# Two graph and expert layers on one core: a smaller last routing group, a denser routing schedule, and parameter loads from another queue

## The edit

Half 3 is no longer one routing group but two, of tiles 0 to 7 and tiles 8 to 15. Each has its own `choose`, `ranks`, `place`, `gates`, its own 16 scatters, its own buffer in HBM and its own blocks: (2 x 8 x 128 + 8 x 255) // 256 = 15, so 30 blocks where 23 were. Beside the blocks of half 0 and half 2 the front takes one step per block; for half 1 `choose` goes from block 11 to 7 and `place` from 13 to 9; for half 3 they stand at 6 and 8 (first group) and 8 and 10 (second group). The first quarter of half 3 is combined within the last group's blocks. The first four row loads of halves 0 and 2 are issued ahead of the evacuation. The 14 parameter transfers are issued by GpSimd, after its constants. A third buffer is filled with zeros. The core of the diff is shown; elsewhere `g % 2`, `NBLK` and whole tiles become `BUF[g]`, `NBK[g]` and slices by `TILES[g]`.

```diff
     SL = 2 * P
-    NBLK = (2 * HW + E * (SL - 1)) // SL
+    GROUPS = [(0, 0, HT), (1, 0, HT), (2, 0, HT), (3, 0, HT // 2), (3, HT // 2, HT // 2)]
+    NG = len(GROUPS)
+    HALF_OF = [h for h, _, _ in GROUPS]
+    FIRST = [t0 for _, t0, _ in GROUPS]
+    TILES = [nt for _, _, nt in GROUPS]
+    NBK = [(2 * nt * P + E * (SL - 1)) // SL for nt in TILES]
+    BLK0 = [sum(NBK[:g]) for g in range(NG + 1)]
+    NBLK = max(NBK)
+    BUF = [0, 1, 0, 1, 2]
+    LAYER = [h // 2 for h in HALF_OF]
+    ROWS_BY_V = (1,)
     NX, NB, NY = 6, 6, 5
 
...
         def half(g):
             return HALF[g] * HT
 
+        def by_tiles(v, g):
+            return v[:, 0:TILES[g] * E].rearrange("p (j e) -> p j e", e=E)
+        def by_experts(v, g):
+            return v[:, 0:TILES[g] * E].rearrange("p (e j) -> p e j", e=E)
+        def quads(g):
+            return range(FIRST[g] // 4, (FIRST[g] + TILES[g]) // 4)
+        def group(h, q):
+            return [g for g in range(NG) if HALF_OF[g] == h and q in quads(g)][0]
...
             def gate_exp(g):
+                nt = TILES[g]
                 pool.wait_ge(gap, g + 1)
-                pool.tensor_tensor(ex[:, :], euler[:, :], dm[:, :], ALU.pow).then_inc(gexp, 1)
+                pool.tensor_tensor(ex[:, 0:nt], euler[:, 0:nt], dm[:, 0:nt], ALU.pow).then_inc(gexp, 1)
...
             def send_rows(g):
                 pool.wait_ge(slots_ready, g + 1)
                 if g < 2:
-                    pool.wait_ge(filled, 16 * 4)
+                    pool.wait_ge(filled, 16 * 6)
+                h = HALF_OF[g]
                 for k in range(2):
-                    for j in range(HT):
+                    for j in range(FIRST[g], FIRST[g] + TILES[g]):
                         pool.indirect_dma_start(
-                            out=xs_d[g % 2], out_offset=bass.IndirectOffsetOnAxis(ap=sli[g][:, k, j:j + 1], axis=0),
-                            in_=XNR[:, j, :], in_offset=None, bounds_check=NBLK * SL - 1,
-                            oob_is_err=False).then_inc(x_sent, 16)
...
-            def fetch_results(g, q, part=(0, 1)):
-                n = 4 * g + q
-                if q == 0 and 0 in part:
-                    pool.wait_ge(rows_mm, NQ * (g - g % 2 + 2))
-                    pool.wait_ge(bias_ready, g - g % 2 + 2)
+                            out=xs_d[BUF[g]], out_offset=bass.IndirectOffsetOnAxis(ap=sli[h][:, k, j:j + 1], axis=0),
+                            in_=XNR[:, j, :], in_offset=None, bounds_check=ROOM[BUF[g]] * SL - 1,
+                            oob_is_err=False).then_inc(x_sent[g], 16)
+            def fetch_results(h, q, part=(0, 1)):
+                n = 4 * h + q
+                g = group(h, q)
+                if q == quads(g)[0] and 0 in part:
+                    pool.wait_ge(rows_mm, NQ * (2 if h < 2 else 4))
+                    pool.wait_ge(bias_ready, 2 if h < 2 else NG)
                     for s in range(NY):
                         pool.wait_ge(y_sent[s], 16 * len([i for i in range(blk_no(g + 1, 0)) if i % NY == s]))
...
+                               z.unsqueeze(1).to_broadcast([P, w // BK, BK])).then_inc(filled, 16)
+                pool.dma_start(v[:, w:n], z[:, 0:n - w]).then_inc(filled, 16)
+            pool.wait_ge(consts, 18)
+            for dst, src in params:
+                pool.dma_start(dst, src).then_inc(params_in, 16)
             pool.wait_ge(prod, T - 4)
             fill(0)
             for q in range(NQ):
                 norm_power(FRONT[0], q)
             fill(1)
+            fill(2)
             gate_exp(0)
             send_rows(0)
...
                 norm_power(FRONT[3], q)
             gate_exp(3)
             send_rows(3)
+            gate_exp(4)
+            send_rows(4)
             for g in range(2, 4):
                 for q in range(NQ):
...
             def choose(g):
                 r = g * R_STEPS
-                dve.wait_ge(lg_done, NQ * (g + 1))
-                nc.vector.tensor_reduce(m[0][:, :], lg[:, :, :], AX.X, ALU.max).then_inc(routed, 1)
+                h, t0, nt = GROUPS[g]
+                lgg = lg[:, t0:t0 + nt, :]
+                lgh = lg2[:, 0:nt, :]
+                eq, cand = by_tiles(pick_w, g), by_tiles(pick_w[:, HT * E:2 * HT * E], g)
+                m0, m1, i0, i1 = [v[:, 0:nt] for v in (m[0], m[1], im[0], im[1])]
+                O0, O1 = O[0][:, 0:nt, :], O[1][:, 0:nt, :]
+                A, incl, excl = by_experts(A_w, g), by_experts(incl_w, g), by_experts(excl_w, g)
+                dve.wait_ge(lg_done, NQ * h + (t0 + nt) // 4)
+                if g:
+                    dve.wait_ge(eid_ready, g)
+                    dve.wait_ge(gates_done, g)
+                nc.vector.tensor_reduce(m0, lgg, AX.X, ALU.max).then_inc(routed, 1)
                 dve.wait_ge(routed, r + 1)
-                nc.vector.tensor_tensor(eq, lg[:, :, :], by_tile(m[0][:, :]), ALU.is_equal).then_inc(routed, 1)
+                nc.vector.tensor_tensor(eq, lgg, by_tile(m0, g), ALU.is_equal).then_inc(routed, 1)
                 dve.wait_ge(routed, r + 2)
...
             def place(g):
                 r = g * R_STEPS
+                h, t0, nt = GROUPS[g]
+                nb_ = NBK[g]
+                rkb = by_experts(lg2[:, :, :].rearrange("p j e -> p (j e)"), g)
                 dve.wait_ge(rk_mm, g + 1)
-                cnt = bank[:, 0, HT * E:HT * E + E]
+                cnt = bank[:, 0, nt * E:nt * E + E]
                 nc.vector.tensor_tensor(over[:, :, :], cnt.unsqueeze(2).to_broadcast([P, E, E]),
                                         thr[:, :].unsqueeze(1).to_broadcast([P, E, E]), ALU.is_gt).then_inc(routed, 1)
                 dve.wait_ge(routed, r + 15)
...
             evacuate(1)
 
             def experts(g, extra):
-                if g % 2:
+                if g in ROWS_BY_V:
                     rows_out(g, 0)
                     rows_out(g, 1)
-                for i in range(NBLK):
-                    if g % 2:
+                for i in range(NBK[g]):
+                    if g in ROWS_BY_V:
                         rows_out(g, i + 2)
                     extra(g, i)
                     result_out(g, i)
 
             def beside_front(g, i):
-                if i in (5, 7, 9, 11):
-                    logit_out(g + 1, (i - 5) // 2)
-                if i in (0, 2, 4, 6):
-                    add_graph(g + 1, i // 2)
-                if i in (1, 3, 5, 7):
-                    front_stats(g + 1, i // 2)
-                if i in (2, 4, 6, 8):
-                    normalise("F", g + 1, i // 2 - 1)
-                if i == 11:
-                    choose(g + 1)
-                if i == 13:
-                    place(g + 1)
-                    bias_rows(g + 1)
-                    gates(g + 1)
+                h = HALF_OF[g] + 1
+                if 4 <= i < 8:
+                    logit_out(h, i - 4)
+                if i == 7 and h == 1:
+                    choose(1)
+                if i == 6 and h == 3:
+                    choose(3)
+                if i == 8 and h == 3:
+                    place(3)
+                    bias_rows(3)
+                    gates(3)
+                    choose(4)
+                if i < 4:
+                    add_graph(h, i)
+                if 1 <= i < 5:
+                    front_stats(h, i - 1)
+                if 2 <= i < 6:
+                    normalise("F", h, i - 2)
+                if i == 9 and h == 1:
+                    place(1)
+                    bias_rows(1)
+                    gates(1)
+                if i == 10 and h == 3:
+                    place(4)
+                    bias_rows(4)
+                    gates(4)
+            def beside_last(g, i):
+                if g == 3 and i in (8, 13):
+                    combine_first(2, (i - 8) // 5)
+                    combine_second(2, (i - 8) // 5)
+                if g == 4 and i in (3, 8):
+                    combine_first(2, (i - 3) // 5 + 2)
+                    combine_second(2, (i - 3) // 5 + 2)
+                if g == 4 and i == 13:
+                    combine_first(3, 0)
+                    combine_second(3, 0)
 
...
                         gates(2)
             evacuate(3)
             experts(2, beside_front)
-            experts(3, beside_combine)
-            for q in range(NQ):
+            experts(3, beside_last)
+            experts(4, beside_last)
+            for q in range(1, NQ):
                 combine_first(3, q)
                 combine_second(3, q)
 
...
                     nc.scalar.activation(xT[n % 2][:, :], bank[:, PX, 0:SL], ACT.Copy).then_inc(xt_ready, 1)
 
             act.preload_act_table_set("natural_log_exp_and_others")
-            act.wait_ge(consts, 8)
-            for dst, src in params:
-                act.dma_start(dst, src).then_inc(params_in, 16)
             act.wait_ge(consts, 9)
...
                     invert(NP + (r - 9) // 2)
                 if r >= 11 and r % 2 and (r - 11) // 2 < KEEP:
                     sensitivity(NP + (r - 11) // 2)
 ```

(138 more changed lines are left out.)

127 lines of the change are left out of this document (64 added, 63 removed).

## The program it belongs to

```python
x = x + gnn0(layernorm(x), adj)      # scale * (adj @ x + beta*x) @ kernel + bias, scale = 1/(rowsum(adj)+beta)
x = x + moe0(layernorm(x))           # layernorm again inside, gelu, b1, b2
x = x + gnn1(layernorm(x), adj)      # where(adj < 1, exp(-(1/adj - 1)**2 / 0.5), 0) @ (x @ W + B)
x = x + moe1(layernorm(x))           # relu, b1, b2

# moe, for every row:
logits = x @ Wr + br                               # 8 numbers
vals, idx = top_k(logits, 2)
w = softmax(vals)
out = sum_k w[k] * (act(x @ W1[idx[k]] + b1[idx[k]]) @ W2[idx[k]] + b2[idx[k]])
```

## Baseline

| | |
|---|---|
| time, median of 3 runs | 925.51 us (923.88 to 927.34) |
| the profiled execution's own time | 922.29 us |
| its span | 920.6 us |
| busy: PE, DVE, ACT, POOL | 718.8, 522.8, 497.1, 383.6 us |
| chain that ended last, by engine | PE 26%; POOL 17%; ACT 15%; issue 11%; DMA 10%; DVE 10%; ACTq 8% |
| the same, by line | PE L1169 11%; POOL L459 10%; ACTq L1072 8%; POOL L475 7%; PE L1272 6% |
| scatters L459, gathers L475 | 128 of each, mean 1261 ns |
| parameters L1072 | 14 transfers on ScalarE's queue |

### Profiler output for the unedited kernel

How to read it: one execution, slowest core, us unless ns; L and a number is a source line. 1 busy time by engine, 2 the same in 40 slices (tenths; PEclk the granted TensorE clock), 3 DMA queues, 4 the chain that set the end, 5 groups by cost and what they waited for, 6 DMA issues and landing times.

```text
span 920.6 us, 10063 instructions
## 1 busy us (share of the span) xinstructions
PE 718.8 (78%) x2720; PEld 426.3 (46%) x2720; DVE 522.8 (57%) x1050; ACT 497.1 (54%) x481; POOL 383.6 (42%) x315
## 2 busy tenths in 40 slices
PE   6992997999989870999869977879998788269700
PEld 2341443554438760886434432345443687158600
DVE  5413754467656520468699998798975345015411
ACT  0005784347595540356799999888798344013200
POOL 2100000218841177565688410020488215775275
PEclk9995998999999995899979989989999899669955
DMA  9993899975874463687748856547831255437622
GB/s 353 418 417 148 300 417 427 423 292 178 298 275 123 128 195 109 180 220 230 266 157 292 298 187 211 182 147 262 289 118 37 87 162 169 137 114 239 215 63 74
DMA packets 84919, 203.37 MB, mean 221 GB/s; under 512 B 13763, under 2 KB 61378, under 8 KB 68610
## 3 DMA queue, kind: packets, MB, share of 16 engines
q1 hardware_dynamic: 58608, 157.07, 48.8%
q0 software_dynamic: 9728, 22.82, 7.5%
q10 hardware_dynamic: 16530, 22.85, 7.3%
HBM read 163.63 MB, written 39.06 MB: 220 GB/s over the span
## 4 chain that ended last, share of the span: by engine, by line
PE 26%; POOL 17%; ACT 15%; issue 11%; DMA 10%; DVE 10%; ACTq 8%; SPq 1%; POOLq 1%; DVEq 0%
PE bank L1169 11%; POOL xs_d L459 10%; ACTq L1072 8%; POOL AG L475 7%; PE bank L1272 6%; ACT slot L1013 5%; ACT slot L1015 5%; PE bank L1284 4%; ACT slot L1027 4%; DMA slot<-in_adj_t 3%; DVE slot L580 2%; DVE slot L585 2%; PE bank L1220 2%; PE bank L1253 2%; DMA w1x<-in_w1b 1%
## 5 line engine op out<-in xcount | busy, mean ns | idle before, releaser
L1169 PE MATMUL bank<-slot,XS 128*128 128x512 f32 x1024 | 469.9, 617 | 41.3 <-DVE slot L568 28.0
L1169 PEld LDWEIGHTS bank<-slot,XS 128*128 128x128 f32 x1024 | 198.6, 198 | 288.4 <-issue 234.7
L1013 ACT ACTIVATE slot<-slot,tiny 128x2048 f32<-128x2048 f32 x64 | 127.6, 1993 | 135.0 <-issue 77.1
L585 DVE SCALAR_TENSOR_TENSOR slot<-slot 128x2048 f32<-128x2048 f32 x64 | 146.4, 2287 | 79.2 <-ACT slot L1015 79.1
L475 POOL DMA_INDIRECT AG<-ys_d,sli x128 | 161.4, 1261 | 68.2 <-issue 37.7
L459 POOL DMA_INDIRECT xs_d<-XNR,sli x128 | 161.4, 1261 | 62.8 <-issue 37.8
L1041 ACT ACTIVATE hT<-bank,b1s 128x256 f32<-128x256 f32 x184 | 77.2, 471 | 149.4 <-PE bank L1272 149.4
L580 DVE SCALAR_TENSOR_TENSOR slot<-slot 128x2048 f32<-128x2048 f32 x64 | 146.1, 2283 | 4.9 <-PE bank L1169 4.9
L418 POOL TENSOR_TENSOR rs<-ve,nhalf 128x4 f32<-128x4 f32 (+1 forms) x29 | 42.8, 1476 | 230.7 <-DVE ve L536 230.6
L1027 ACT ACTIVATE slot<-slot,minus 128x2048 f32<-128x2048 f32 x64 | 127.2, 1988 | 1.4 <-DVE slot L585 1.4
L1015 ACT ACTIVATE slot<-slot 128x2048 f32<-128x2048 f32 x64 | 122.3, 1911 | 2.0
(11 more groups left out here) (104 smaller groups left out, 362.5 us busy)
## 6 DMA issues: line engine op xcount, KB each, us to landing
slot<-in_adj_t SPq DMA_DIRECT2D x105, 1024.0 KB, 6.4
xb<-xs_d ACTq DMA_DIRECT2D x92, 128.0 KB, 3.3
ys_d<-yb SPq DMA_DIRECT2D x92, 128.0 KB, 3.5
sens_d<-slot ACTq DMA_DIRECT2D x10, 1024.0 KB, 9.5
slot<-sens_d SPq DMA_DIRECT2D x10, 1024.0 KB, 4.8
w1x<-in_w1a SPq DMA_DIRECT2D x46, 128.0 KB, 2.8
w1x<-in_w1b SPq DMA_DIRECT2D x46, 128.0 KB, 3.4
xs_d<-hT POOLq DMA_DIRECT2D x2, 2816.0 KB, 27.8
```

What stands on the lines that cost most here:

```text
L585: nc.vector.scalar_tensor_tensor(v, v, 2.0, v, ALU.subtract, ALU.mult).then_inc(square, 1)
L1013: nc.scalar.activation(v, v, ACT.Ln, bias=tiny[:, :]).then_inc(logged, 1)
L1169: ins = nc.tensor.matmul(bank[:, 4 * (p % 2) + b, :], XS[:, t, :], slots[s][:, b * BK:(b + 1) * BK], start=i == 0, stop=i == T - 1)
```

## On the chip

| | before | changed |
|---|---|---|
| time, median | 925.83 us (923.88 to 927.34, 4 runs) | 893.63 us (893.58 to 894.37, 4 runs) |
| the profiled execution's own time | 922.29 us | 893.58 us |
| its span | 920.6 us | 891.9 us |

Timed again beside the experiments, the kernel before took 922.47 to 928.16 us in six runs; a seventh, at a granted clock of 0.553, took 1293.53 us and is left out.

What follows compares the result with a forecast made beforehand. Three stages matter, each bounded by something else: ScalarE's parameter transfers at the start, waits for scatters in the first layer and at the second layer's end. -16 -10 -10 -2 = -38 gives 887 us, range 870 to 902.

Steps and rivals of the forecast that it cites:

- early loads: Loading the first rows early, and the earlier graph rows: -1 to -2 us.
- The start: Kernel start: parameter transfers issued by idle GpSimd hold nobody; 28 x 0.56 = 15.7 us of DMA time returns, taken as -16.
- Half 1 placed earlier: First layer, TensorE idling for group 1's scatters: placing four blocks earlier, at 2.46 us a block, gives -10 us.
- The end of the second layer: Half 3's scatters near 757, its 30 blocks end about 882 against 869.7, 16 fewer gathers give -21: net -9 to -10.
- The step that named the stall: Last group's gates wait for GpSimd's power behind 16 scatters; TensorE stops, half 2's blocks end near 806 instead of 788.
- The strongest way to end slower: Start's DMA time not recovered, blocks stretch by as much as is skipped, end costs exceed gathers: 932 us; slower 0.03.
- third part: Second layer's end: 7 more blocks with two hand-overs and the stalled gates cost more than the gathers give.

## Review

### Why the prediction held, and which of its terms were mis-sized

The prediction was 887 us, in a range of 870 to 902, as a sum of four terms: -16 for the parameters, -10 for placing half 1 earlier, -9 to -10 for the end of the second layer, -1 to -2 for early loads. Measured were 893.63 us. The main cause of the gain is the first: with the parameter transfers moved to GpSimd and nothing else changed, the kernel took 906.71 us, which is 19.1 us of the 32.2 by the medians and 15.5 us of the 28.7 between the traces. The rest is the denser schedule: with half 3 as one group again and all else as in the changed kernel it took 894.06 us, 12.65 less than with the parameters alone moved. The split of half 3 adds nothing to speak of.

The sum was 38 us, and so 6 us too large by the medians and 9 between the traces. The 3.5 us between these two counts are the kernel before's own spread: its profiled execution took 922.29 us, its median was 925.83.

**The start: right in cause and size, with one link missing.** The step said that ScalarE, busy issuing 14 transfers (until 79 us; the 77.1 us of the row are its idle time), held VectorE's in-order work and through it TensorE, that the DMA engines idled meanwhile (28 us at a share of 0.44, a loss of 15.7 us), and that all of it would come back. With the transfers on GpSimd the window has a share of 1.01, and the first scatter came 16.1 us earlier (16.0 with this edit alone). VectorE and TensorE were held as the step said, in the kernel before (a square of VectorE that needs ScalarE's Exp, from its timeline, then TensorE's wait for a tile that VectorE prepares: what it waited for, us in total, times, longest):

```profile
83.16 2.29 DVE L585 SCALAR_TENSOR_TENSOR slot<-slot 128x2048 f32<-128x2048 f32 x1 [30.11 <-ACT slot L1015]
```

```profile
PE bank L1169 <- DVE slot L568: 17.9, 1, 17.9
```

But TensorE was not what emptied the DMA engines. From 69 to 97 us the sync queue, which loads the matrix, stood at one wait of 28.0 us for the store of the first transformed unit, which ScalarE computes and issues; it went on standing for some 11 us after TensorE had started again (85.77). Both waits hang on ScalarE, so the edit removes both and the term came out. Whether TensorE's stop alone would have emptied the DMA engines, no run shows.

Two transfers of 64 KB, one of them a single row sent to 127 partitions, held ScalarE's queue most of the time, in ScalarE's timeline of the kernel before:

```profile
8.22 16.62 ACTq L1072 DMA_DIRECT2D hT<-in_kern  x1
24.88 38.97 ACTq L1072 DMA_DIRECT2D Wm<-in_wm  x1
63.87 2.39 ACTq L1072 DMA_DIRECT2D Bm<-in_bm  x1
```

and in GpSimd's of the changed kernel:

```profile
33.39 0.59 POOL L520 DMA_DIRECT2D Wm<-in_wm  x1
33.97 0.54 POOL L520 DMA_DIRECT2D Bm<-in_bm  x1
```

All 14 took 72 us on ScalarE and 7.8 us on GpSimd. The Trainium skill, in "Trainium Kernel Development and Optimization", section Key Constraints, says that transfers issued from several engines run on the same 16 DMA engines, and that spreading them "only saves the sequencer's issue time". This case's traces agree: what the move gave back is ScalarE's issue time and what waited for it.

**Half 1 placed earlier: right mechanism, too large.** The step took 2.46 us for each of four blocks saved, -10, and another -1 to -2 for early loads. It named the right wait. TensorE stood for group 1's rows, first in the kernel before and then in the changed one:

```profile
367.37 0.69 PE L1253 MATMUL bank<-ident,xb 128*128 128x128 f32 x2 [25.31 <-DMA xb<-xs_d]
```

```profile
343.31 0.69 PE L1347 MATMUL bank<-ident,xb 128*128 128x128 f32 x2 [15.62 <-DMA xb<-xs_d]
```

But the first scatter of half 1 came 24.1 us earlier, 16.1 of them from the start, so both terms together gave 7.9 instead of 11 to 12. Set against the run with the parameters alone moved, 0.7 us are there at the second block's last products (265.95 against 266.63 us), and from these to the scatter it took 33.29 us instead of 40.56: 7.3 for the pace. The 2.46 us was a mean over a stage with waits for `w1x` and a start at a granted clock of 0.50 (813 to 818 us). The blocks that are skipped are bare ones, in TensorE's timeline of the kernel before:

```profile
314.44 1.05 PE L1284 MATMUL bank<-slot,hT 128*128 x8
316.41 1.05 PE L1284 MATMUL bank<-slot,hT 128*128 x8
```

1.97 us each, 7.9 for four, less what the packed blocks add. With the old pace put back beside half 0 the first scatter of half 1 came 9.8 us later and the kernel took 902.36 us, 8.7 us more, so what is gained there is mostly kept to the end. That is more than the 7.3 us of the pace: from the second block's last products to the scatter this run took 40.55 us, as with the parameters alone moved, and the other 2.5 us were there at those products, 0.7 of them from the stages ahead and the rest in the stretch where TensorE worked at a granted clock of 0.53 instead of 1.00 (261 to 268 us).

**The end of the second layer: every piece there, the sum too hopeful.** By half 2's first scatter the two kernels are 23.1 us apart (635.76 and 658.86), 1.0 less than the 24.1 at half 1's. Counted from there, the scatters of half 3 start 10.6 us earlier (expected 12). The step that named the stall was right: the last group's gates wait on VectorE for a power that stands in GpSimd's order behind 16 scatters, and half 2's blocks were expected to end near 806 us instead of 788, counted without the earlier shifts; they ended at 782.5, which with the 23.1 us added is 805.6. In the changed kernel VectorE stood 11.90 us for that power, and TensorE 10.6 us with it. The 30 blocks ended at 860.0, or 883.1 counted so, against 882 expected. From the first gather behind the last matmul to the start of the last gather it took 19.56 us (863.15 to 882.71) instead of 40.47 (872.97 to 913.44): -20.9, as expected. But 1.9 us came back between the last store and the end: 4.4 us (887.48 to 891.9) instead of 2.5 (918.15 to 920.6). There the queue of stores waits at the program's end, first in the kernel before and then in the changed one:

```profile
SPq L94 <- DMA out_x<-X: 1.7, 1, 1.7
SPq L94 <- PEq L94: 0.2, 1, 0.2
```

```profile
SPq L106 <- PEq L106: 1.8, 1, 1.8
```

The wait for TensorE's sequencer is also there, with 2.1 us, when half 3 is one group again, and 0.2 us when only the parameters are moved: it comes with the denser schedule's program and not with the split. What holds the sequencer no run shows. Net, between the traces: -28.7 at the end less -23.1 at half 2's first scatter, -5.6 instead of -9 to -10. The prediction's own pieces, 12.3 us for the later last matmul and -21 behind it, make -8.7 rather than the -9 to -10 that it carried on; of the 3.1 us from there, 1.0 lies in the last matmul (13.3) and 1.9 at the program's end.

**What the split is worth was not said apart, and should have been.** The prediction took half 3's earlier placing and its split into one term. Put back to one group of 16 tiles, with the dense schedule kept, the kernel took 894.06 us against 893.63: nothing. Its two gains (no wait of 15.45 us for rows, 16 gathers fewer behind the last block) are eaten by the stalled gates, 7 more blocks at about 2 us and a second hand-over. With the last group's gates computed later, beside a block of half 3 (at 784 us, when GpSimd's power had been done since 757), it took 882.33 us: the stall costs 11.3 us by the medians (9.9 between the traces), and the split is then worth 11.7.

**The strongest way to end slower, 932 us,** needed three things. The DMA time at the start came back; one step per block did not stretch the blocks by what was skipped (7.3 us remained of 7.9); only its third part came true: 7 more blocks, two hand-overs and the stalled gates cost about what the split gives.

### What to carry to other kernels

Here ScalarE's queue, issuing 14 transfers while most of the time another queue filled the DMA engines, held its own engine for 72 us; look at the first array operation of each engine and at "issue" in front of it, and give start-up transfers to an engine that has nothing to do. Where the DMA engines idle, ask the loading queue itself what it waits for. Before an in-order engine is given a short operation for another (here a power of 1.7 us for the gates), look what stands ahead of it in that engine's order, and put the consumer where its result is not needed yet. Price each part of a change by itself: a part worth nothing hides easily in a change worth 3%.

### What the runs showed that was not expected

One 64 KB transfer kept ScalarE's queue for 38.97 us and another for 16.62, while the same two transfers took GpSimd 0.59 and 0.55 us to issue, in both cases with the DMA engines full (418 GB/s in the stretch of each long issue, 398 in that of GpSimd's). It was not so for every transfer: on ScalarE the first two and the last five took 0.42 to 0.90 us, against 0.54 to 0.80 for all 14 on GpSimd. The Trainium skill, in "DMA: Bandwidth & Descriptors", section SWDGE vs HWDGE vs iDMA, calls the hardware path of the scalar and sync queues the one with "faster setup". The first two transfers agree (0.52 and 0.42 us against GpSimd's 0.80 and 0.56); for the two long ones, with the DMA engines full, the issue on ScalarE was the slower one by far, and here the measurement decides. What held it (the queue, or something shared with the sync queue) no run here tells.
